# Output projection of the heads inside the second expert stage

## The edit

The stage `head_output` is gone. Its work is four steps of the second expert stage: `o_high` (ScalarE, unit 2), `o_low` (GpSimd, unit 3), `o_project` (TensorE, unit 7) and `o_add` (VectorE, unit 8), each for the tile two ahead; tiles 0 and 1 are done before the loop. SyncE loads heads and `x` tile by tile. The step `copy` moves from unit 9 to unit 10.

```diff
-    FAR = dict(copy=9, turn=12, moments=12, aggregate=13, deviation=13, rows=15)
+    FAR = dict(copy=10, turn=12, moments=12, aggregate=13, deviation=13, rows=15)
...
+    OUTPUT = dict(o_high=2, o_low=3, o_project=7, o_add=8)
...
+            self.o_bank = [sh.y, sh.up[2]]
...
+            elif self.OUTPUT.get(s) == u and not beyond(t, 2):
+                prepare(s, t + 2, parity)
+
+    def output_bank(self, t):
+
+        return self.o_bank[t] if isinstance(t, int) and t < 2 else self.sh.bank
+
+    def sync_heads(self, sync):
+        for t in range(TILES):
+            wait(sync, self.heads_loaded, t * 16)
+            wait(sync, self.o_low_done, t - 1)
+            sync.dma_start(self.heads_in[t % 2][:, :],
+                           column(self.heads, t)).then_inc(self.heads_loaded, 16)
+            wait(sync, self.x_loaded, t * 16)
+            sync.dma_start(column(self.k.xT, t), column(self.source, t)).then_inc(self.x_loaded, 16)
...
+            if s == "o_high":
+                act.wait_ge(self.heads_loaded, (t + 1) * 16)
+                wait(act, self.o_projected, t - 1)
+                nc.scalar.activation(self.o_high[parity][:, :], self.heads_in[parity][:, :],
+                                     ACT.Copy).then_inc(self.o_high_done, 1)
+            elif s == "copy":
+                if self.heads is not None and not beyond(t, 0):
+                    act.wait_ge(self.o_added, t + 1)
...
+            prepare("o_high", 0, 0)
+        prepare("copy", 0, 0)
+        if self.heads is not None:
+            prepare("o_high", 1, 1)
+        for s, t in (("rows", 0), ("high", 0), ("copy", 1), ("exp", 0), ("rows", 1)):
...
+            if s == "o_low":
+                pool.wait_ge(self.o_high_done, t + 1)
+                nc.gpsimd.tensor_tensor(self.o_low[parity][:, :], self.heads_in[parity][:, :],
+                                        self.o_high[parity][:, :],
+                                        ALU.subtract).then_inc(self.o_low_done, 1)
...
+            prepare("o_low", 0, 0)
+        prepare("deviation", 0, 0)
+        if self.heads is not None:
+            prepare("o_low", 1, 1)
...
+            if s == "o_add":
+                dve.wait_ge(self.o_projected, t + 1)
+                dve.wait_ge(self.x_loaded, (t + 1) * 16)
+                nc.vector.scalar_tensor_tensor(column(k.xT, t), self.output_bank(t)[:, :],
+                                               k.biases[:, 3:4], column(k.xT, t), ALU.add,
+                                               ALU.add).then_inc(self.o_added, 1)
...
+            if s == "o_project":
+                pe.wait_ge(self.o_low_done, t + 1)
+                pe.wait_ge(self.o_high_done, t + 1)
+                if not (isinstance(t, int) and t < 2):
+                    norm.wait_back(pe, t)
+                three_passes(nc, self.output_bank(t)[:, :], k.proj_part(3),
+                             (self.o_high[parity][:, :], self.o_low[parity][:, :])
+                             ).then_inc(self.o_projected, 1)
...
+            prepare("o_project", 0, 0)
+        prepare("turn", 0, 0)
+        if self.heads is not None:
+            prepare("o_project", 1, 1)
+        for s, t in (("back", 0), ("logits", 0), ("turn", 1)):
...
-def head_output(nc, k, prefix):
...
-            for part in range(TILES // PART):
-                sync.dma_start(column(heads, part, PART * TILE),
-                               column(k.heads_dram, part, PART * TILE)
-                               ).then_inc(heads_loaded[part], 16)
...
-        experts = Experts(nc, k, m, sh, None, True)
+        experts = Experts(nc, k, m, sh, k.x_dram, True, k.heads_dram)
...
+            experts.sync_heads(sync)
             over_tiles(sync, store)
...
-        head_output(nc, k, "heads_out_")
         late_stages(nc, k, "late_", out)
```

More of the change, by code:

```diff
@@ L605, with __init__ @@
                  cut_rest=10, diagonals=10, w_turn=11, w_copy=11, share=12, share_copy=12)
-    def __init__(self, nc, k, m, sh, source, followed):
+    OUTPUT = dict(o_high=2, o_low=3, o_project=7, o_add=8)
+    def __init__(self, nc, k, m, sh, source, followed, heads=None):
         self.nc, self.k, self.sh, self.source, self.followed = nc, k, sh, source, followed
+        self.heads = heads
+        if heads is not None:
+            self.heads_in = [m.sb(f"heads_in{i}", [P, TILE], F32) for i in range(2)]
+            self.o_high = [m.sb(f"o_high{i}", [P, TILE], F32R) for i in range(2)]
+            self.o_low = [m.sb(f"o_low{i}", [P, TILE], F32R) for i in range(2)]
+            self.o_bank = [sh.y, sh.up[2]]
+            (self.heads_loaded, self.o_high_done, self.o_low_done, self.o_projected,
+             self.o_added) = m.sems("heads_loaded o_high_done o_low_done o_projected o_added")
         self.router = Router(nc, k, m, sh.norm, sh.route)
@@ L640, in prepare @@
         def prepare(s, t, parity):
-            if s == "copy":
-                if self.source is not None:
+            if s == "o_high":
[6 more added lines that the diff above has]
+                    act.wait_ge(self.o_added, t + 1)
+                elif self.source is not None and not beyond(t, 0):
                     act.wait_ge(self.x_loaded, (t + 1) * 16)
@@ L664, in scalar @@
         steps = ("copy", "high", "exp", "w_copy", "share_copy", "rows")
-        for s, t in (("copy", 0), ("rows", 0), ("high", 0), ("copy", 1), ("exp", 0), ("rows", 1)):
+        if self.heads is not None:
+            steps += ("o_high",)
+            prepare("o_high", 0, 0)
[3 more added lines that the diff above has]
+        for s, t in (("rows", 0), ("high", 0), ("copy", 1), ("exp", 0), ("rows", 1)):
             prepare(s, t, t)
@@ L690, in prepare @@
         def prepare(s, t, parity):
-            if s == "deviation":
+            if s == "o_low":
[3 more added lines that the diff above has]
+                                        ALU.subtract).then_inc(self.o_low_done, 1)
+            elif s == "deviation":
                 wait(pool, norm.normed, t)
@@ L701, in gpsimd @@
         steps = ("low", "diagonals", "deviation")
-        for s, t in (("deviation", 0), ("low", 0), ("deviation", 1), ("diagonals", 0)):
+        if self.heads is not None:
+            steps += ("o_low",)
+            prepare("o_low", 0, 0)
+        prepare("deviation", 0, 0)
+        if self.heads is not None:
+            prepare("o_low", 1, 1)
+        for s, t in (("low", 0), ("deviation", 1), ("diagonals", 0)):
             prepare(s, t, t)
@@ L722, in vector @@
     def vector(self, dve):
-        nc, sh, norm, router, units = self.nc, self.sh, self.sh.norm, self.router, self.UNITS
+        nc, k, sh, norm, router, units = (self.nc, self.k, self.sh, self.sh.norm, self.router,
+                                          self.UNITS)
         router.chain(dve)
@@ L729, in prepare @@
         def prepare(s, t, parity):
-            if s == "moments":
+            if s == "o_add":
[4 more added lines that the diff above has]
+                                               ALU.add).then_inc(self.o_added, 1)
+            elif s == "moments":
                 wait(dve, norm.offset_done, t)
@@ L753, in vector @@
                  "moments", "aggregate")
-        for s, t in (("moments", 0), ("aggregate", 0), ("shift", 0), ("moments", 1),
+        if self.heads is not None:
+            steps += ("o_add",)
+            prepare("o_add", 0, 0)
+        for s in ("moments", "aggregate"):
+            prepare(s, 0, 0)
+        if self.heads is not None:
+            prepare("o_add", 1, 1)
+        for s, t in (("shift", 0), ("moments", 1),
                      ("aggregate", 1), ("total", 0), ("choose", 0), ("search", 0),
@@ L805, in prepare @@
         def prepare(s, t, parity):
-            if s == "turn":
+            if s == "o_project":
[6 more added lines that the diff above has]
+                             ).then_inc(self.o_projected, 1)
+            elif s == "turn":
                 norm.turn(pe, t)
@@ L820, in tensor @@
         steps = ("back", "logits", "w_turn", "share", "turn")
-        for s, t in (("turn", 0), ("back", 0), ("logits", 0), ("turn", 1)):
+        if self.heads is not None:
+            steps += ("o_project",)
+            prepare("o_project", 0, 0)
+        prepare("turn", 0, 0)
+        if self.heads is not None:
+            prepare("o_project", 1, 1)
+        for s, t in (("back", 0), ("logits", 0), ("turn", 1)):
             prepare(s, t, t)
```

## The program it belongs to

```python
x = x + 0.5 * L0_ffn(layernorm(x))          # experts, first pass
x = x + L0_attn(layernorm(x))               # 16 heads, softmax over the batch axis
x = x + 0.5 * L0_ffn(layernorm(x))          # experts, second pass
x = x + 0.5 * L1_ffn(layernorm(x))
x = x + L1_attn(layernorm(x))
x = x + 0.5 * L1_ffn(layernorm(x))

def L0_attn(x, ...):
    ...
    heads = jnp.einsum('hbqk,bkhd->bqhd', attn, V).reshape(B, S, dm)
    return heads @ Wo.T + bo
```

## Where the time went without the edit

| | |
|---|---|
| three runs, us | 3072.99, 3069.92, 3072.08 (median 3072.08) |
| profiled execution, us | 3072.81, span 3071.0 |
| PE busy over the span | 2635.5 us (86%) |
| DVE, ACT, POOL busy | 2524.7, 1876.2, 2164.3 us |
| window 1946 to 1983 us (head output): PE busy, granted clock, DMA share | 18.41 us, 0.74, 0.56 |
| window 1983 to 2003 us (start of the late stages): PE busy, clock | 9.50 us, 0.57 |
| window 2003 to 2050 us: PE busy, clock | 44.77 us, 0.86 |

### One profiled run, no edit

One profiled execution on the slowest core, in us unless ns is written; L12 is line 12 of the kernel. 1 busy time (PEld: TensorE's weight loads), 2 busy tenths in 40 slices (PEclk: granted clock), 3 DMA queues, 4 the chain that ended last, 5 costly groups with the idle time before them and its releaser, 6 DMA issues. The chain is left out here.

```text
span 3071.0 us, 77897 instructions
## 1 busy us (share of the span) xinstructions
PE 2635.5 (86%) x25776; PEld 2026.8 (66%) x25776; DVE 2524.7 (82%) x4228; ACT 1876.2 (61%) x3247; POOL 2164.3 (70%) x1419
## 2 busy tenths in 40 slices
PE   5999999976677777777777777499999999999998
PEld 3777777754455555555555555277777777777776
DVE  5777777768899999999999999377777776777776
ACT  4666666645456666565666656266666666666665
POOL 3666666646799999999999999556666666751256
PEclk9999999988899999999999999789999999999999
DMA  3000000025111111111111111200000000000001
GB/s 115 1 1 0 0 0 0 1 86 133 41 36 36 33 33 32 31 35 31 31 32 33 31 31 28 112 1 1 0 0 0 0 0 1 0 1 1 0 18 38
DMA packets 85574, 77.02 MB, mean 25 GB/s; under 512 B 62832, under 2 KB 71408, under 8 KB 83952
## 3 DMA queue, kind: packets, MB, share of 16 engines
q1 hardware_dynamic: 83360, 71.35, 8.3%
q10 hardware_dynamic: 2128, 4.62, 0.4%
HBM read 50.76 MB, written 25.17 MB: 25 GB/s over the span
## 5 line engine op out<-in xcount | busy, mean ns | idle before, releaser
L1499 POOL TENSOR_TENSOR heads_e<-heads_e,heads_inverse 128x2048 f32<-128x2048 f32 x256 | 1049.1, 4104 | 96.0 <-ACT heads_inverse L1464 92.3
L1472 ACT ACTIVATE heads_e<-heads_score 128x1024 f32<-128x1024 f32 x512 | 511.2, 1024 | 385.2 <-PE heads_score L1369 371.4
L1423 DVE TENSOR_REDUCE heads_top<-heads_score 128x64 fp32r<-128x1024 f32 x512 | 601.9, 1220 | 11.4 <-PE heads_score L1359 11.4
L1430 DVE TENSOR_REDUCE heads_total<-heads_e 128x128 f32<-128x2048 f32 x256 | 583.9, 2281 | 0.0
L709 POOL TENSOR_TENSOR late_h_low<-late_h,late_h_high 128x512 fp32r<-128x512 f32 x256 | 330.2, 1290 | 210.9 <-ACT late_h_high L634 210.4
L1369 PE MATMUL heads_score<-heads_top,heads_minus 128*128 128x512 f32 x1024 | 365.4, 450 | 132.0 <-DVE heads_top L1423 126.1
L709 POOL TENSOR_TENSOR moea_h_low<-moea_h,moea_h_high 128x512 fp32r<-128x512 f32 x256 | 330.3, 1290 | 208.7 <-ACT moea_h_high L634 208.0
L1382 PE MATMUL heads_heads<-heads_e,heads_values 128*32 128x128 f32 x8192 | 290.9, 281 | 114.5 <-ACT heads_heads_out L1454 112.4
L1369 PEld LDWEIGHTS heads_score<-heads_top,heads_minus 128*128 128x128 f32 x1024 | 160.9, 191 | 284.2 <-DVE heads_top L1423 265.1
L1359 PEld LDWEIGHTS heads_score<-heads_queries,heads_keys 128*128 128x128 bf16 x8192 | 266.8, 100 | 112.7 <-issue 75.3
L1359 PE MATMUL heads_score<-heads_queries,heads_keys 128*128 128x64 bf16 x8192 | 304.9, 196 | 32.3 <-DMA heads_queries<-thirds_q 18.4
(11 more groups left out here) (269 smaller groups left out, 6067.8 us busy)
## 6 DMA issues: line engine op xcount, KB each, us to landing
heads_keys<-thirds_k SPq DMA_DIRECT2D x512, 32.0 KB
heads_queries<-thirds_q SPq DMA_DIRECT2D x512, 32.0 KB
thirds_q<-heads_in_thirdsq SPq DMA_DIRECT2D x48, 128.0 KB, 2.3
thirds_k<-heads_in_thirdsk SPq DMA_DIRECT2D x48, 128.0 KB, 2.3
xT<-in_xT SPq DMA_DIRECT2D x16, 256.0 KB, 2.7
x_kept<-xT SPq DMA_DIRECT2D x1, 4096.0 KB, 13.3
heads_kept<-heads_heads_out SPq DMA_DIRECT2D x256, 16.0 KB
heads_out_heads<-heads_kept SPq DMA_DIRECT2D x4, 1024.0 KB, 14.1
```

What stands on the lines that cost most here:

```text
L1423: nc.vector.tensor_reduce(top[half][:, :], score[slot][:, :].rearrange("p (b q) -> p q b", b=BATCH), AX.X, ALU.max).then_inc(top_done, 1)
L1430: nc.vector.tensor_reduce(total[slot % 2][:, :], e[slot][:, :, :, :].rearrange("p a q t -> p q a t"), AX.XY, ALU.add).then_inc(summed, 1)
L1472: nc.scalar.activation(e[c][:, :, half * HALF:(half + 1) * HALF, :], score[slot][:, :].rearrange("p (a t q) -> p a q t", a=BATCH // 2, t=2 ...
L1499: nc.gpsimd.tensor_tensor(e[piece][:, :, :, :], e[piece][:, :, :, :], inverse[piece % 2][:, :].unsqueeze(1).unsqueeze(3).broadcast_to([P, ...
```

## Measured

Change in run time: -0.24%.

The changed kernel takes 3066.54 us in the median of 20 runs, against 3072.64 us for the kernel before: 0.9976 of its time, with a 95% interval of 0.9969 to 0.9983.

The account below looks back on a forecast made before the run. The prediction took the loop to be bound by TensorE, so only added matmuls count there. A 30.4 us gain at the start less 9.8 us of projections gave 20.6 us less, 3051.5 us, range 3045 to 3058.

Parts of the forecast that it names:

- The start: Ahead of the second expert stage's loop: dropping the head output's own stage was to gain 30.4 us.
- the first copy of `x` into the normalisation: Start of the late stage: it waits only for tile 0, so starts at about 1952.7, 31.6 us earlier.
- tile 1's projection: Start, on TensorE: stands ahead of tile 0's turn back and waits for GpSimd, estimated at 1.2 us.
- TensorE's clock at the start of the loop: Start of the loop, where the clock was low before: could move the time by some us either way.
- The matmuls in the loop: TensorE in the loop: 14 projections of three passes, 0.70 us each, add 9.8 us, all on the path.
- The other steps should find room: Loop: high part (0.63 us, ScalarE), 1.29 us on GpSimd and 0.75 us on VectorE should be hidden.
- The other side: Loop: new steps run in series with the matmuls, 3.4 us per tile, 47 us, giving 3089 us; chance slower 0.03.

## Review

### Why the prediction was right in direction and wrong in size

**The main cause.** The kernel became 6.1 us faster and not 20.6 us, because the addition of the heads' output, 0.75 us on VectorE in unit 8 of a tile's 16 units, makes TensorE wait 0.85 us in nearly every tile. VectorE runs its routing steps for the next tile in units 2 to 10, and TensorE turns (transposes) their result in unit 11. Delayed by the addition, the last of these steps ends when TensorE already stands at the turn. In the trace of the changed kernel that step ends 0.80 us after the last matmul ahead of the turn has ended (2205.45 against 2204.65). With the addition alone left out of the loop the kernel took 3053.60 us instead of 3066.54, a tile's period fell from 39.35 to 38.50 us, and the wait was gone.

**The start: right.** Forecast was a gain of 30.4 us, from dropping the stage with its large loads and its barrier and making only two tiles ahead of the loop. The traces show 30.4 us: from the first load's issue to the first gate product it was 50.29 us and is 19.89 us. The parts were near as well: 31.86 us earlier for the first copy of `x` into the normalisation (forecast 31.6), 1.46 us for tile 1's projection (forecast 1.2). That the sum met to a tenth is luck, since both parts were off by 0.26 us and the errors cancel. The steps named for the first copy add up to 2.7 + 3.87 + 0.75 = 7.32 us, where the forecast reckoned with about 7.6 us; 7.38 us was measured.

**TensorE's clock at the start of the loop: no effect between the two profiles.** The forecast let it move the time by some us either way. In both, the first 21 us from the first gate product ran at a granted clock of 0.50 (1.2 GHz): from 1995.34 to 2016.00 us before, and from 1969.98 to 1991.00 us after. From there on it was 0.99 and 1.00 (2.4 GHz).

**The matmuls in the loop: right.** Forecast was 0.70 us per tile for the three passes of the projection, 9.8 us in all. With the turn of the routing weights moved one unit later both with and without the change, the periods are 38.27 and 37.53 us, so the projection costs 0.74 us, about 10.4 us over the 14 tiles that are projected in the loop.

**"The other steps should find room": the step that failed.** The forecast put the three steps beside the projection at nothing: the high part on ScalarE, the low part on GpSimd and the addition on VectorE. For ScalarE and GpSimd it held: the waits of TensorE's matmuls show only one on either of them, the one on ScalarE that was there before, 3.2 us in all from 2030 to 2550 us against 2.7. For VectorE it rested on a share, more than a fifth of the stage free. But that free time lies mostly in other units: from unit 5 to the last routing step VectorE was busy for 12.19 of 13.23 us in the kernel before (2208.79 to 2222.02), and the last routing step ended 0.05 us before TensorE began the turn. The addition costs VectorE's stream 0.88 us there (from the start of the step ahead of it to the start of the next product it is 0.45 us without the addition and 1.33 us with it), and 0.85 us of it reached TensorE. The term counted as zero measured 14 x 0.85 = 11.9 us at most; the trace has 11.1 us of it in 14 waits, since the first two last only 0.46 us. The last turn of the stage, in the pass that has no addition any more, does not wait. With it the loop costs 21.9 us more than before (first gate product to the first product of the next stage: 612.06 us before, 633.92 after), and 30.4 - 21.9 leaves 8.5 us, inside the measured 5 to 10.

**What could have been read.** TensorE's busy share of 99.5% looked like an engine that waits for nothing. Behind it stood a wait of the weight load for the last routing step, 0.41 us in each of 14 tiles. Moving the turn by one unit in the kernel before takes that wait away and shortens the tile by 0.23 us, while the busy time in the same 300 us hardly differs (298.36 us against 298.41). The Trainium skill says in "Perfetto Trace Analysis", section Identifying the Most-Contended Engine, that the busy share of matmuls is not a good measure of how close TensorE is to its limit, because pipelined matmuls look smaller in the trace. The trace agrees that the share was a poor measure, but here it erred the other way: 99.5% looked full, though 0.23 us per tile was a wait.

**The other side.** The rival named for a slower kernel, all four new steps in series with the matmuls (3.4 us per tile), did not come about. Besides the projection itself only the addition lengthened the tile, and it did so through VectorE's routing steps. The projection does not cause the wait: with one pass of it in place of three, the wait stayed at 0.86 us and the tile was 0.47 us shorter.

**A loss that need not be.** With the turn and what follows it one unit later in both expert stages, and all four new steps where the change put them, the kernel took 3048.83 us, 0.9915 of the kernel before (0.9897 to 0.9933). That is 17.7 us below the changed kernel. An estimate from the periods comes near: 14 x 0.85 = 11.9 us for the wait that the change had brought, and 2 x 14 x 0.23 = 6.4 us for the small wait at the turn that both expert stages had before. Moving the addition itself to another unit was not tried.

### What to carry to other kernels

Before a step is put into an engine's free time, look for the consumer of what that engine makes next: the room is the slack of that one hand-over in that unit, not the free share of the stage. A wait of a weight load can show where the slack has already gone, even when matmuls seem to follow without a gap; it need not cost time each time, and here only the one at the turn was tried, not the two longer ones on the list of the kernel before (8.8 and 6.2 us in 14 tiles, against 5.8 us). Moving the consumer can be worth more than shortening the step: with the turn one unit later a tile took 38.27 us, and with the addition left out altogether 38.50 us.

### What the runs showed of the hardware beyond that

The time at which the head output's first load is issued varies between profiled executions, with nothing changed in the stages ahead of it: 1945.05 us in the profile before, 1950.09 after, 1946.53 without the addition in the loop and 1950.31 with one pass of the projection in place of three. That spread of 5 us is as large as the net gain, so a single pair of spans (3071.0 and 3067.5 us) would have shown 3.5 us; the sum per stage, 8.5 us, lies within the 5 to 10 us of the repeated runs.

VectorE's addition with a column of biases began 0.34 us after the step ahead of it in the middle of the routing steps, where the next product began after 0.12 us (2217.44 to 2217.56 us before). What the gap consists of was not tried.
